# DLRM interaction tower: one padded spread triple, another order of the first loads, and second-turn weight work moved between lookups

## The chip, the cores and the metric

The kernel runs on one core of one Trainium2 chip. The metric is the device time of one execution in microseconds (us). Before the change it took 362.34 us, the median of 3 runs (361.57 to 365.01).

## The reference

A batch of 2048 samples has 26 table indices each and 128 dense features. The 26 looked-up rows and the dense row make 27 vectors of 128; all 351 pairwise dot products are taken, and a small network follows. Cut to what matters:

```python
e = jnp.stack([tbl_t[ids[:, t]] for t in range(26)], axis=1)        # (2048, 26, 128)
combined = jnp.concatenate([dense[:, None, :], e], axis=1)          # 27 vectors
inter = jnp.einsum('bfd,bgd->bfg', combined, combined)[:, iu0, iu1] # pairs f < g
h = jnp.concatenate([dense, inter, dense], axis=1)                  # 607 columns
h = jnp.maximum(h @ W_top1 + b_top1, 0.0)                           # 512
h = jnp.maximum(h @ W_top2 + b_top2, 0.0)                           # 256
y = h @ W_top3
```

All is float32. Most products are made of three faster ones: each operand is split into a rounded high part and the low rest.

## The kernel before, in words

The samples go in 8 turns of 256, each in two halves `b` of 128. The order of the work on each engine is written out by hand; engines meet only in semaphores.

- **Lookups** (`look_up`). Ten small tables stay on chip. For lookup `u` the indices are spread over all partitions (`spread_ids`, ACT, into the bank `psI`), DVE compares them with the row numbers (`make_onehot`, L523), and PE multiplies the table's high and low parts with the one-hot matrix (L329, L330). ACT moves the result to `vecT` (`move_lookup`, L698). There are three one-hot buffers and two banks, so lookup `u` needs `move_lookup(u - 2)`, and one-hot `u` needs lookup `u - 3`.
- **Gathers**. The other 16 tables are fetched by indirect DMAs that POOL issues, 16 per half and turn, four to a pack (L297). PE transposes a pack (`transpose`, L345), ACT or DVE moves it to `vecT` (`pack`).
- **Pair products** (`gram`, L367). One matmul per pair of samples; ACT and DVE copy the result to `gsb`, 27 rows per half. Then nine DMAs, one per triple of columns, spread it over the partitions of `terms` (`spread_triple`, L211). Triple `t` takes `HEIGHT[t]` rows of 1536 bytes; offsets are sums of the heights, and behind them stands one bias row.
- **Network**. ACT makes `terms_high` (`high_terms`, L739), DVE makes `terms_low` (`low_terms`, L575), and PE runs layers 1 to 3 for the turn before, between the work of the present turn. In a turn PE's order is lookups 0 to 6, transposes of packs 0 and 1 of half 0, lookup 7, packs 2 and 3, lookups 8 and 9, first chunk of layer 1 for the turn before, pair products of half 0, the other chunks, transposes of half 1 with layer 2 between them, pair products of half 1, layer 3.

Three places matter here.

**Start.** SP loads the indices of the first gathers, then the ten tables of 512 KB, then the rest. ACT issues the first indices in three DMAs (128, 384 and 768 KB; `FIRST_IDS`). The first four tables are used unsplit in turn 0, so that PE needs only their load (L326). The others (4 to 9 first) must be split: `high_item` (L680) and `raw_to_bank` (L690) on ACT, then `low_table` (L548) on DVE, which alternates with the one-hots.

**Turn 1** (`one_turn(1, True, True)` on ACT and DVE). The four blocks of the layer-1 weights and the layer-2 weights are split here: `high_item` (L680), `weights_to_bank` (L731), `low_weights` (L562), `high_second_weights` (L735) and `low_second_weights` (L566). SP sends `load_dense` and the index loads for turn 2 only when both `low_terms` are done (`sp.wait_ge(low_ready, turn * 2)`). ACT's `move_dense` waits for the first, its `spread_ids(2, 0)` for the second, and the last `move_lookup` stands behind both.

**End.** For half 1 of turn 7 the nine triples are dealt to three queues: SP triples 4, 7, 8, ACT triples 5, 6, POOL triples 0 to 3. PE meanwhile runs 28 filler matmuls (L477), then waits for `high_last_pairs` (L748), and finishes the network (L483 to L488, L400 to L409).

Of the kernel before, what the change touches and what calls it, by code (L numbers as in the profile page):

```python
# [15 lines left out]
LOOKUPS = len(LOOKUP_TABLES)  # L16
BLOCKS = 8
HOTS = 3
# [19 lines left out]
PLACE_SAMPLE = [64 * (p // 64) + 32 * (p % 2) + p % 64 // 2 for p in range(P)]  # L38


HEIGHT = [2, 5, 8, 11, 14, 17, 20, 23, 26]
TRIPLES = len(HEIGHT)
OFFSET = [sum(HEIGHT[:t]) for t in range(TRIPLES)]

# [15 lines left out]
RAW = 4  # L60
# [4 lines left out]
def build(nc, dense_t, gather_ids, lookup_ids, gather_tables, lookup_tables, w_terms, w2, b2, w3, out):  # L65
# [4 lines left out]
    with ExitStack() as ctx:  # L70
# [91 lines left out]

        SPREAD = 16 * TRIPLES

        ACT_TRIPLES, POOL_TRIPLES = [5, 6], [0, 1, 2, 3]
        SP_TRIPLES = [t for t in range(TRIPLES) if t not in ACT_TRIPLES + POOL_TRIPLES]

        block = ctx.enter_context(nc.Block())

# [35 lines left out]
        def ids_to_partitions(queue, turn, u, n, to):  # L205
            return queue.dma_start(to, lookup_ids[turn, :, u:u + n, :])

        def spread_triple(queue, b, t, done=None):

            flat = "p j s -> p (j s)"  # L210
            queue.dma_start(terms[OFFSET[t]:OFFSET[t] + HEIGHT[t], b, 0:COLS, :].rearrange(flat),  # L211
                            gsb[ROWS * b:ROWS * b + HEIGHT[t], COLS * t:COLS * (t + 1), :].rearrange(flat))\
                 .then_inc(spread_in[b] if done is None else done, 16)

        @block.sync
        def _(sp):
# [18 lines left out]
                    spread_triple(sp, b, t)  # L235

            sp.dma_start(idx[:, 0:2, :], gather_ids[:, 0:2, :]).then_inc(idx_in[0], 16)
            for n in (0, 1, 4, 2, 5, 3, 6, 7, 8, 9):
                load_table(sp, n)
            load_dense(0)  # L240
            sp.dma_start(idx[:, 2:, :], gather_ids[:, 2:, :]).then_inc(idx_in[1], 16)
# [269 lines left out]
        def _(dve):  # L511
# [45 lines left out]
            def low_weights(j):  # L557
                n = LOOKUPS + j
                _, high, low = item(n)
                dve.wait_ge(item_high, SPLIT_AT[n] + 1)  # L560
                dve.wait_ge(raw_in_bank, SPLIT_AT[n] + 1)
                dve.tensor_tensor(low, psM[:, j % 2, :], high.bitcast(fp32), ALU.subtract).then_inc(item_low, 1)  # L562
# [10 lines left out]
            def low_terms(m, b):  # L573
                dve.wait_ge(high_ready, m * 2 + b + 1)
                dve.tensor_tensor(terms_low[:, b, :, :], terms[:, b, :, :], terms_high[:, b, :, :].bitcast(fp32),  # L575
                                  ALU.subtract).then_inc(low_ready, 1)
# [31 lines left out]
            def one_turn(turn, more, first=False):  # L608
                for u in range(HOTS, LOOKUPS - 1):
                    make_onehot(turn, u)  # L610
                    if first and u % HOTS == HOTS - 1:
                        for j in ((0, 1) if u == 2 * HOTS - 1 else (2, 3)):
                            low_weights(j)
                if first:
                    make_onehot(turn, LOOKUPS - 1)
                low_terms(turn - 1, 0)
                low_terms(turn - 1, 1)
                if first:
                    low_second_weights()
                else:  # L620
                    make_onehot(turn, LOOKUPS - 1)
                if more:
                    make_onehot(turn + 1, 0)
                low_h1(turn - 1, 0)
                if more:
                    make_onehot(turn + 1, 1)
                gram(turn, 0, 0)
                if not more:
                    gram(turn, 0, 1)
                low_h1(turn - 1, 1)  # L630
                if more:
                    gram(turn, 0, 1)
                low_h1(turn - 1, 2)
                low_h1(turn - 1, 3)
                for k in V_PACKS[1]:
                    pack(turn, 1, k)
                if more:
                    make_onehot(turn + 1, 2)
                if not more:
                    low_terms(turn, 0)  # L640
                    dve.wait_ge(high_ready, TURNS * 2)
                    low_last(COLS, TERMS)
                for r in range(2):
                    gram(turn, 1, r)
# [11 lines left out]
        def _(act):  # L656
# [110 lines left out]
                act.dma_start(out[:, bass.ds(m * SPAN, SPAN)], y).then_inc(y_stored, 16)  # L767

            act.sem_inc(y_stored, 16)
            for n, (u, end) in enumerate(FIRST_IDS):  # L770
                ids_to_partitions(act, 0, u, end - u, first_ids[:, u:end, :]).then_inc(first_ids_in[n], 16)

            act.wait_ge(first_ids_in[0], 16)
            act.activation(psM[:, 0, 0:SPAN], first_ids[:, 0, :], ACT.Copy).then_inc(first_ids_spread, 1)
# [36 lines left out]
            spread_ids(1, 2)  # L811
            gram(0, 1, 1, True)
            act.wait_ge(constants_in, 16 * 2)
            for n in range(LOOKUPS, ITEMS):
                high_item(n)

            def one_turn(turn, more, first=False):
                for u in range(MID):
                    move_lookup(turn, u)
                    if u % 2 == 0 and 3 <= u // 2 + 2 < COUPLES:  # L820
                        spread_ids(turn, u // 2 + 2)
                    if first and u == 1:
                        weights_to_bank(0)
                        weights_to_bank(1)
                    if first and u == 3:
                        high_second_weights()
                if first:
                    weights_to_bank(2)
                    weights_to_bank(3)
                high_terms(turn - 1, 0)  # L830
                high_terms(turn - 1, 1)
                pack(turn, 0, 0)
                pack(turn, 0, 1)
                move_lookup(turn, MID)
                if more:
                    spread_ids(turn + 1, 1)
                for k in range(2, PACKS):
# [100 lines left out]
```

## Time and profile before

| | |
|---|---|
| median of 3 runs | 362.34 us |
| profiled execution | 362.77 us |
| its span | 359.9 us |
| PE, DVE, ACT, POOL busy | 342.4, 264.4, 196.9, 247.9 us |
| one-hot (L523) | 79 times, 2283 ns |
| indirect gather (L297) | 256 times, 957 ns |
| mean granted clock of PE | 0.995 |

The span runs from the first to the last instruction; the profiled execution has 2.9 us more around it. POOL's gathers follow one another with gaps of 0.3 us that the profile calls issue. In all rows the time counts from the start of the span.

### The profile page before, as it was taken

How to read it: one execution, taken by the hardware profiler on the slowest of the kernel's cores; microseconds unless marked ns; L12 is line 12 of the kernel's file. 1: busy time of each engine (PE TensorE's matmuls, PEld its weight loads, DVE VectorE, ACT ScalarE, POOL GpSimd, SP SyncE). 2: the span in 40 equal slices, each digit the busy share in tenths (PEclk: the TensorE clock that was granted, in tenths of full speed). 3: DMA queues.
4: the chain of work that ended last, by engine and by line, in shares of the span. 5: the costliest groups of instructions: out<-in, count | busy, mean ns of one | idle time of the engine just before them, and what ended most of it. 6: DMA issues, size and time to landing. Idle time of an engine off the chain costs nothing.

```text
span 359.9 us, 10356 instructions
## 1 busy us (share of the span) xinstructions
PE 342.4 (95%) x4242; PEld 328.4 (91%) x4242; DVE 264.4 (73%) x221; ACT 196.9 (55%) x358; POOL 247.9 (69%) x267
## 2 busy tenths in 40 slices
PE   8978878979999999999999999999999999999967
PEld 7877778879999999999999999999999999999966
DVE  7799788968599666977599667976598767945411
ACT  2699888654537544574547544574447444555412
POOL 6777777777777777777777777777777777771010
PEclk9999999999999999999999999999999999999989
DMA  7995424342333423352333423352433423221000
GB/s 285 389 368 163 110 60 112 97 132 74 105 99 74 137 68 97 94 153 52 103 105 74 131 64 98 93 153 56 104 102 81 123 66 99 66 63 28 15 22 0
DMA packets 22268, 38.85 MB, mean 108 GB/s; under 512 B 6660, under 2 KB 11500, under 8 KB 22252
## 3 DMA queue, kind: packets, MB, share of 16 engines
q0 software_dynamic: 8320, 16.83, 18.4%
q1 hardware_dynamic: 13436, 20.44, 17.7%
q10 hardware_dynamic: 496, 1.38, 1.0%
q8 instruction: 8, 0.13, 0.2%
q14 instruction: 8, 0.07, 0.1%
HBM read 35.52 MB, written 0.01 MB: 99 GB/s over the span
## 4 chain that ended last, share of the span: by engine, by line
PE 77%; DVE 6%; ACT 6%; DMA 6%; issue 3%; SPq 2%; POOL 0%; DVEq 0%; ACTq 0%; POOLq 0%
PE psT L329 18%; PE psT L330 17%; PE psT L367 8%; PE psG L367 8%; PE psM L384 4%; PE psG L345 3%; PE psM L389 3%; PE psM L385 3%; PE psT L345 3%; DVE onehot L523 3%; DMA raw_table<-tbl 3%; DMA terms<-gsb 2%; PE psM L400 2%; PE psM L409 2%; PE psM L401 2%
## 5 line engine op out<-in xcount | busy, mean ns | idle before, releaser
L297 POOL DMA_INDIRECT rows<-tbl,idx x256 | 245.0, 957 | 79.3 <-issue 75.6
L523 DVE TENSOR_TENSOR onehot<-psI,row_number 128x2048 fp32r<-128x2048 f32 x79 | 177.4, 2283 | 30.5 <-PE psT L330 16.2
L329 PE MATMUL psT<-onehot,table_high 128*128 128x256 f32 x608 | 149.4, 287 | 3.6 <-DVE onehot L523 2.2
L330 PE MATMUL psT<-onehot,table_low 128*128 128x256 f32 x608 | 146.8, 283 | 0.0
L329 PEld LDWEIGHTS psT<-onehot,table_high 128*128 128x128 f32 x608 | 116.3, 191 | 7.4 <-issue 3.6
L330 PEld LDWEIGHTS psT<-onehot,table_low 128*128 128x128 f32 x608 | 116.5, 192 | 0.0
L698 ACT ACTIVATE vecT<-psT 128x256 f32<-128x256 f32 x80 | 50.5, 633 | 59.4 <-PE psT L330 59.3
L367 PE MATMUL psT<-vecT 128*64 128x54 f32 x1024 | 33.2, 223 | 5.1 <-ACT vecT L698 3.6
L367 PEld LDWEIGHTS psT<-vecT 128*64 128x64 f32 x1024 | 31.2, 138 | 7.4 <-issue 4.0
L367 PE MATMUL psG<-vecT 128*64 128x54 f32 x1024 | 32.8, 222 | 0.0
L367 PEld LDWEIGHTS psG<-vecT 128*64 128x64 f32 x1024 | 31.3, 138 | 0.0
L719 ACT ACTIVATE gsb<-psT 27x432 f32<-27x432 f32 x32 | 16.7, 521 | 22.2 <-PE psT L367 22.0
L384 PE MATMUL psM<-terms_high,w_high 128*128 128x256 f32 x112 | 28.6, 288 | 0.0
L385 PE MATMUL psM<-terms_high,w_low 128*128 128x256 f32 x112 | 27.9, 282 | 0.0
L581 DVE SCALAR_TENSOR_TENSOR h_low<-psM,h_high 128x256 fp32r<-128x256 f32 x30 | 12.7, 423 | 20.4 <-ACT h_high L752 20.2
L501 DVE COPY gsb<-psT 27x432 f32<-27x432 f32 x32 | 19.4, 606 | 9.4 <-PE psT L367 8.9
L752 ACT ACTIVATE h_high<-psM 128x256 fp32r<-128x256 f32 x30 | 11.5, 384 | 26.3 <-PE psM L389 22.7
L672 ACT ACTIVATE psI<-ids 128x512 f32<-128x512 int32 x35 | 23.5, 672 | 2.2 <-DMA ids<-lookup_ids 2.1
L719 ACT ACTIVATE gsb<-psG 27x432 f32<-27x432 f32 x32 | 16.7, 520 | 11.8 <-PE psG L367 11.6
L384 PEld LDWEIGHTS psM<-terms_high,w_high 128*128 128x128 f32 x112 | 21.3, 190 | 0.4
L385 PEld LDWEIGHTS psM<-terms_high,w_low 128*128 128x128 f32 x112 | 21.3, 190 | 0.0
L711 ACT ACTIVATE vecT<-psG 128x512 f32<-128x512 f32 x32 | 21.2, 734 | 0.0
(82 smaller groups left out, 400.3 us busy)
## 6 DMA issues: line engine op xcount, KB each, us to landing
ids<-lookup_ids SPq DMA_DIRECT2D x35, 256.0 KB
raw_table<-tbl SPq DMA_DIRECT2D x10, 512.0 KB, 11.0
rows<-tbl,idx POOLq DMA_INDIRECT x256
raw_w<-w_terms SPq DMA_DIRECT2D x5, 256.0 KB, 12.9
terms<-dense_t SPq DMA_DIRECT2D x8, 128.0 KB
first_ids<-lookup_ids ACTq DMA_DIRECT2D x1, 768.0 KB, 8.6
terms<-gsb SPq DMA_DIRECT2D x16, 39.0 KB
terms<-gsb SPq DMA_DIRECT2D x16, 34.5 KB
```

The lines of the kernel that those rows point to most:

```text
L297: pool.indirect_dma_start(out=rows[b][:, s, :], out_offset=None, in_=table, in_offset=bass.IndirectOffsetOnAxis(ap=idx[:, 2 * turn + b, s: ...
L329: pe.matmul(o, table_high[u][:, k, :], hot, start=k == 0, stop=False)
L330: last = pe.matmul(o, table_low[u][:, k, :], hot, start=False, stop=k == BLOCKS - 1)
L345: last = pe.transpose(pack_bank(b, k)[:, s * P:(s + 1) * P], rows[b][:, k * PACK + s, :], ident[:, :])
L367: last = pe.matmul(gram_banks(r)[64 * t:64 * t + 64, h, g * 2 * VECTORS:(g + 1) * 2 * VECTORS], vecT[:, at:at + 2, :].rearrange("d s v -> ...
L384: pe.matmul(o, w1_high[:, j, w], terms_high[:, :, j, :], start=j == 0, stop=False)
L385: pe.matmul(o, w1_low[:, j, w], terms_high[:, :, j, :], start=False, stop=False)
L523: dve.tensor_tensor(onehot[u % HOTS][:, :, :], (psM[:, 0, 0:SPAN] if first and u == 0 else psI[n][:, u % 2, :]) .unsqueeze(1).to_broadcast ...
L672: act.activation(psI[q % 2][:, 0:n, :], ids[q % 2][:, 0:n, :], ACT.Copy).then_inc(ids_spread[q % 2], 1)
L698: act.activation(vecT[:, :, 1 + GATHERS + u], psT[:, u % 2, 0:SPAN], ACT.Copy)\
L711: act.activation(*pack_places(b, k), ACT.Copy).then_inc(moved, 1)
L719: last = move_gram(lambda to, of: act.activation(to, of, ACT.Copy), b, r, q)
```

## The change

- `HEIGHT[7]` is 24 where it was 23. All offsets behind it move by one, and the bias row is row 127. The added row carries products whose weights are zero.
- The last spread is dealt anew: ACT triples 6, 4 (20 and 14 rows), SP triples 5, 8, 7 (17, 26 and 24 rows). POOL keeps triples 0 to 3.
- First loads: SP loads tables 0, 4, 1, then the third index block (768 KB), then 5, 2, 6, 3, 7, 8, 9. ACT issues only the first two index blocks.
- Turn 1 on ACT: the four `high_item` of the weights no longer stand in one row ahead of the turn, but two behind lookup 0's move and two behind lookup 3's; `high_second_weights` goes from behind move 3 to behind move 5; `weights_to_bank(2)` and `(3)` go from ahead of `high_terms` to behind move 7.
- Turn 1 on DVE: `low_weights(2)` and `(3)` go from ahead of the last one-hot to behind it, and both `low_terms` go from behind that one-hot to ahead of it.

```diff
-HEIGHT = [2, 5, 8, 11, 14, 17, 20, 23, 26]
+HEIGHT = [2, 5, 8, 11, 14, 17, 20, 24, 26]
...
-        ACT_TRIPLES, POOL_TRIPLES = [5, 6], [0, 1, 2, 3]
-        SP_TRIPLES = [t for t in range(TRIPLES) if t not in ACT_TRIPLES + POOL_TRIPLES]
+
+        ACT_TRIPLES, POOL_TRIPLES, SP_TRIPLES = [6, 4], [0, 1, 2, 3], [5, 8, 7]
...
+
+        def load_first_ids(queue, n):
+            u, end = FIRST_IDS[n]
+            ids_to_partitions(queue, 0, u, end - u, first_ids[:, u:end, :]).then_inc(first_ids_in[n], 16)
...
-            for n in (0, 1, 4, 2, 5, 3, 6, 7, 8, 9):
+            for n in (0, RAW, 1):
+                load_table(sp, n)
+            load_first_ids(sp, 2)
+            for n in (5, 2, 6, 3, 7, 8, 9):
                 load_table(sp, n)
...
-                    if first and u % HOTS == HOTS - 1:
-                        for j in ((0, 1) if u == 2 * HOTS - 1 else (2, 3)):
-                            low_weights(j)
-                if first:
-                    make_onehot(turn, LOOKUPS - 1)
+                    if first and u == 2 * HOTS - 1:
+                        low_weights(0)
+                        low_weights(1)
                 low_terms(turn - 1, 0)
                 low_terms(turn - 1, 1)
+                make_onehot(turn, LOOKUPS - 1)
                 if first:
+                    low_weights(2)
+                    low_weights(3)
                     low_second_weights()
-                else:
-                    make_onehot(turn, LOOKUPS - 1)
...
-            for n, (u, end) in enumerate(FIRST_IDS):
-                ids_to_partitions(act, 0, u, end - u, first_ids[:, u:end, :]).then_inc(first_ids_in[n], 16)
+            load_first_ids(act, 0)
+            load_first_ids(act, 1)
...
-            for n in range(LOOKUPS, ITEMS):
-                high_item(n)
 
             def one_turn(turn, more, first=False):
                 for u in range(MID):
...
+                    if first and u in (0, 3):
+                        for j in ((0, 1) if u == 0 else (2, 3)):
+                            high_item(LOOKUPS + j)
                     if first and u == 1:
                         weights_to_bank(0)
                         weights_to_bank(1)
-                    if first and u == 3:
+                    if first and u == 5:
                         high_second_weights()
-                if first:
-                    weights_to_bank(2)
-                    weights_to_bank(3)
...
                 move_lookup(turn, MID)
+                if first:
+                    weights_to_bank(2)
+                    weights_to_bank(3)
```

ACT at the entry of turn 1, before. The first row splits the four weight blocks; L698 is `move_lookup`, L731 `weights_to_bank`, L672 `spread_ids`, L735 the layer-2 weights, L739 `high_terms`, L711 `pack`.

```order
L680 ACTIVATE w_high<-raw_w 128x512 x4
L698 ACTIVATE vecT<-psT 128x256 x2
L731 ACTIVATE psM<-raw_w 128x512 x2
L698 ACTIVATE vecT<-psT 128x256
L672 ACTIVATE psI<-ids 128x512
L698 ACTIVATE vecT<-psT 128x256
L735 ACTIVATE w_high<-raw_w 128x1024
L698 ACTIVATE vecT<-psT 128x256
L672 ACTIVATE psI<-ids 128x512
L698 ACTIVATE vecT<-psT 128x256 x2
L731 ACTIVATE psM<-raw_w 128x512 x2
L739 ACTIVATE terms_high<-terms 128x512 x2
```

The same place on ACT, now, where line numbers are six higher (L704 is `move_lookup`).

```order
L704 ACTIVATE vecT<-psT 128x256
L686 ACTIVATE w_high<-raw_w 128x512 x2
L704 ACTIVATE vecT<-psT 128x256
L737 ACTIVATE psM<-raw_w 128x512 x2
L704 ACTIVATE vecT<-psT 128x256
L678 ACTIVATE psI<-ids 128x512
L704 ACTIVATE vecT<-psT 128x256
L686 ACTIVATE w_high<-raw_w 128x512 x2
L704 ACTIVATE vecT<-psT 128x256
L678 ACTIVATE psI<-ids 128x512
L704 ACTIVATE vecT<-psT 128x256
L741 ACTIVATE w_high<-raw_w 128x1024
```

The first move now stands ahead of any weight work, and two of the four blocks come three lookups later.

DVE in the later part of turn 1, before: one-hots (L523), `low_weights` (L562), `low_terms` (L575), layer-2 weights (L566).

```order
L562 TENSOR_TENSOR w_low<-psM,w_high 128x512 x2
L523 TENSOR_TENSOR onehot<-psI,row_number 128x2048 x3
L562 TENSOR_TENSOR w_low<-psM,w_high 128x512 x2
L523 TENSOR_TENSOR onehot<-psI,row_number 128x2048
L575 TENSOR_TENSOR terms_low<-terms,terms_high 128x512 x2
L566 TENSOR_TENSOR w_low<-raw_w,w_high 128x1024
```

The same place on DVE, now.

```order
L569 TENSOR_TENSOR w_low<-psM,w_high 128x512 x2
L530 TENSOR_TENSOR onehot<-psI,row_number 128x2048 x3
L582 TENSOR_TENSOR terms_low<-terms,terms_high 128x512 x2
L530 TENSOR_TENSOR onehot<-psI,row_number 128x2048
L569 TENSOR_TENSOR w_low<-psM,w_high 128x512 x2
L573 TENSOR_TENSOR w_low<-raw_w,w_high 128x1024
```

`low_terms`, for which SP waits, has moved ahead of the last one-hot and of the second pair of `low_weights`.

## Rows read from the trace of the kernel before

**Rows 1.** Stretches: length, busy PE, PEld, DVE, ACT, POOL, clock, DMA share, GB/s.

```profile
52.46:79.85 27.39, 23.45 (x189) 22.52 (x189) 22.30 (x16) 19.34 (x36) 20.99 (x22) 1.00 0.41 110
97.72:120.25 22.53, 22.53 (x191) 22.40 (x192) 18.07 (x11) 12.72 (x24) 17.02 (x19) 1.00 0.40 104
120.25:138.06 17.81, 17.81 (x337) 16.85 (x337) 13.21 (x17) 8.40 (x17) 13.26 (x15) 1.00 0.34 90
```

**Rows 2.** Waits of PE, 52 to 98 us: total, times, longest.

```profile
PE psT L367 <- ACT vecT L698: 2.2, 1, 2.2
PE psT L329 <- ACT vecT L698: 1.1, 1, 1.1
```

**Rows 3.** Timeline of ACT in turn 1: start, length, operation, idle before it.

```profile
54.66 2.19 ACT L680 ACTIVATE w_high<-raw_w 128x512 fp32r<-128x512 f32 x4
...
77.66 0.63 ACT L704 ACTIVATE vecT<-terms 128x128 f32<-128x128 f32 x2 [2.62 <-DMA terms<-dense_t]
78.63 0.60 ACT L672 ACTIVATE psI<-ids 128x512 f32<-128x512 int32 x1 [0.33 <-DMA ids<-lookup_ids]
```

**Rows 4.** Timeline of DVE in turn 1.

```profile
62.11 1.28 DVE L562 TENSOR_TENSOR w_low<-psM,w_high 128x512 fp32r<-128x512 f32 x2
63.30 6.68 DVE L523 TENSOR_TENSOR onehot<-psI,row_number 128x2048 fp32r<-128x2048 f32 x3
...
73.29 1.29 DVE L575 TENSOR_TENSOR terms_low<-terms,terms_high 128x512 fp32r<-128x512 f32 x2
```

**Rows 5.** Timeline of the SP queue in turn 1.

```profile
74.61 0.39 SPq L224 DMA_DIRECT2D terms<-dense_t  x1
75.03 4.55 SPq L206 DMA_DIRECT2D ids<-lookup_ids  x3
```

**Rows 6.** Timeline of ACT at the start.

```profile
11.33 1.06 ACT L680 ACTIVATE table_high<-raw_table 128x1024 fp32r<-128x1024 f32 x1 [4.42 <-DMA raw_table<-tbl]
...
17.63 1.06 ACT L680 ACTIVATE table_high<-raw_table 128x1024 fp32r<-128x1024 f32 x1 [0.73 <-DMA raw_table<-tbl]
```

**Rows 7.** Timeline of DVE at the start.

```profile
13.40 1.23 DVE L548 TENSOR_TENSOR table_low<-psM,table_high 128x1024 fp32r<-128x1024 f32 x1 [2.49 <-ACT psM L690]
...
20.07 1.22 DVE L548 TENSOR_TENSOR table_low<-psM,table_high 128x1024 fp32r<-128x1024 f32 x1
```

**Rows 8.** Timeline of PE at the start.

```profile
13.88 7.17 PE L326 MATMUL psT<-onehot,raw_table 128*128 128x256 f32 x32 [0.31 <-ACT vecT L698]
```

**Rows 9.** Stretch at the start, columns as in the first group.

```profile
2.30:17.60 15.30, 14.99 (x69) 13.21 (x69) 11.68 (x7) 7.97 (x11) 11.26 (x12) 1.00 1.00 382
```

**Rows 10.** Timeline of POOL: last gather of turn 1 and of turn 7.

```profile
83.07 0.95 POOL L297 DMA_INDIRECT rows<-tbl,idx  x1 [0.30 <-issue]
...
324.71 0.94 POOL L297 DMA_INDIRECT rows<-tbl,idx  x1 [0.30 <-issue]
```

**Rows 11.** Stretch behind that gather of turn 1, columns as in the first group.

```profile
85.40:85.95 0.55, 0.55 (x7) 0.55 (x6) 0.09 (x1) 0.38 (x1) 0.38 (x1) 1.00 0.00 0
```

**Rows 12.** Timeline of PE: transposes of packs 2 and 3, turn 1.

```profile
89.72 1.04 PE L345 MATMUL psT<-ident,rows 128*128 128x128 f32 x8
```

**Rows 13.** Chain of waits, spreads of turn 7: start, length, what.

```profile
333.47 2.98 DMA terms<-gsb
...
342.85 4.22 DMA terms<-gsb
```

**Rows 14.** Stretches at the end, columns as in the first group.

```profile
334.90:335.20 0.30, 0.30 (x13) 0.30 (x12) 0.00 (x0) 0.23 (x1) 0.00 (x0) 1.00 0.46 118
335.45:336.00 0.55, 0.55 (x26) 0.55 (x24) 0.00 (x0) 0.00 (x0) 0.00 (x0) 1.00 0.07 25
346.20:347.10 0.90, 0.00 (x0) 0.00 (x0) 0.00 (x0) 0.00 (x0) 0.00 (x0) 1.00 0.00 0
347.73:351.14 3.41, 3.41 (x16) 3.41 (x17) 0.96 (x2) 0.38 (x1) 0.00 (x0) 0.50 0.00 0
```

**Rows 15.** Timeline of PE: restart behind the last spread.

```profile
347.73 0.58 PE L483 MATMUL psM<-terms_high,w_high 128*128 128x256 f32 x1 [3.01 <-ACT terms_high L748]
```

## The prediction

> **What bounds the kernel now.** I first read the busy shares of the page: PE is busy 95%, so only a wait of PE can be won, or a wait must be kept off it. Then I cut the span into stages [rows 1]. From lookups to pair products PE takes 22.53 us in turn 2, all of it busy; the rest of that turn takes 17.81, so a steady turn is 40.34 us, bound by PE, and an edit to another engine wins nothing in it. The same stage takes 27.39 us in turn 1, with 23.45 busy. Who PE waited for there [rows 2]: moves of ACT, 1.1 us near lookup 2 and 2.2 us ahead of the pair products. The start is next [rows 6 to 8], then the chain at the end, where the last spread takes 4.22 us to land [rows 13] and PE restarts after 3.01 us of nothing [rows 15]. Last comes the engine that hardly shows: POOL issues its gathers one behind the other, and never waits for PE long enough to matter. From the last gather of turn 1 to that of turn 7 are (324.71 - 83.07) / 6 = 40.27 us a turn [rows 10], 0.07 less than PE's.
>
> **Turn 1.** All times here are on the clock of the trace before. The four splits of weights (2.19 us) ahead of the first move go [rows 3]: the move starts at 54.66 and not at 56.88, so the 1.1 us stall goes. Per lookup PE takes 1.92 us (22.53 for ten lookups, 16 transposes and a 1.65 us chunk), and one one-hot takes 2.2 [rows 4]. A new stall of 0.9 comes at lookup 6: its one-hot ends at about 61.4 + 1.3 + 2.2 = 64.9 (61.4 is the 62.11 of the trace less the 0.7 that PE's first stall had cost DVE), since two `low_weights` (1.28) still stand ahead, while PE is ready at 64.0. Lookup 7 ends at 69.5, the transposes at 70.6 (0.3 late, for ACT's `high_terms` and packs), lookup 8 at 72.5, lookup 9 at 74.6, the chunk of layer 1 at 76.2. The one-hot of lookup 9 ends at 72.6, the second `low_weights` at 73.9, in time for that chunk.
>
> The 2.2 us stall is a chain: `low_terms` ends at 74.58 [rows 4], only then SP issues the dense load and the indices [rows 5], they land at 77.66 and 78.6, and the last move stands behind both on ACT [rows 3]. `low_terms` now stands ahead of the last one-hot and ends at 70.4. The loads land at 73.5 and 74.4, and the last move ends at 75.4, before PE's 76.2. The two `weights_to_bank` put behind move 7 (1.2 us) delay packs 2 and 3, which have 3 us to spare. So the pair products start at 76.2 instead of 79.85: **3.6 us**. What remains (0.9 and some tenths) is DVE's extra work.
>
> **Start.** Before, table 4 is the third, behind 2.90 MB with the indices, and ACT has it at 11.33; the seventh, at 4.97 MB, at 17.63 [rows 6]: 0.33 MB/us, against 382 GB/s with the gathers in [rows 9]. By that slope the new order has table 4 (1.59 MB) at 7.4, table 5 (3.42) at 12.9, table 2 (3.95) at 14.5, and table 3 at 17.6. DVE waits 2.49 us for table 4's copy before 13.40 [rows 7]; that goes. The next limit is table 5: 12.9 + 1.06 + 1.0 for ACT's two copies, then 1.2 and a one-hot of 2.2, so the split that stood at 20.07 [rows 7] stands at 18.3: 1.8 us. Against it, table 2 comes later, and PE starts lookup 2 at 14.5 rather than 13.88 [rows 8]. But behind the unsplit lookups PE waits for DVE anyway, and the 0.6 is absorbed within two lookups. At the end of turn 0 the last gather of half 1 lands only about 0.7 us before its use, so I keep **1.4** of the 1.8.
>
> **POOL's cap.** 1.4 + 3.6 = 5.0 us, but the gathers do not move: nothing in the change touches POOL before turn 7's end. The gather of 83.07 has its data in by 85.4 [rows 10, 11]. From a quiet DMA to a landing are 0.9 us for POOL's queue (346.2 to 342.85 + 4.22) [rows 13, 14], so it lands at about 86.2. PE's eight transposes begin at 89.72, the last four at 90.25 [rows 12]. That leaves 4.0 us, after which PE waits for POOL. The later turns give nothing back, since PE's turn is the longer one by 0.07. So start and turn 1 together: **4.0 us**, the cap rather than the sum. The bounds are 3.6 (start worth nothing) and 5.0 (the rows land sooner than I think).
>
> **Steady turns.** One row more in one of nine DMAs: 0. SP waits long in each turn, and the cover is PE's 40.34.
>
> **End.** In the spread of half 0 the share of the DMA engines is 0.46 while the 26-row triple moves, and 0.07, about one engine of 16, for the next half microsecond [rows 14]. One transfer is thus run by a single engine, and the chain waits 2.98 us for the last one [rows 13]. No row shows a 24-row triple. The bounds are: like the 26-row one (0.3 us of packets) or like the one that fills an engine (23 x 61 ns = 1.4 us, an estimate from 1536 bytes at 25 GB/s [rows 14]). I take the first, since the rows with many engines are the ones on either side in size that are even. The Trainium skill (DMA: Bandwidth & Descriptors, on why a DMA increments its semaphore by 16) says that a copy uses the largest number of engines up to 16 that divides its row count; by it 23 and 17 rows go to one engine, 24 to twelve and 26 to thirteen. By that page 17 rows would stay on one engine, and the backlog shrinks by 21 rows of 40; the sum is the same. The trace agrees in so far as one engine is busy at 0.07; which transfer it works on no row says.
>
> For half 0 of turn 7 the terms land about 0.7 us sooner, DVE is free sooner, and its last copy ends 0.45 sooner; past that PE's own pair products hold it. For half 1 the tail of one-engine packets goes: quiet at 346.2 becomes quiet at about 344.9, so 1.3 us. Together the restart comes at 345.95 instead of 347.73: **1.8 us**. PE then stands idle for 1.2 us behind its fillers, not 3.01. Behind 3.01 the granted clock was 0.50 for 3.41 us, that is 1.2 GHz instead of 2.4 [rows 14, 15]. Behind the 2.2 us wait of turn 1 it stayed at 1.00 [rows 1, 2]. So the clock holds, and 3.41 us at half rate, worth up to 1.7, cost about **1.6** less. End: 3.4 us.
>
> **Sum.** 4.0 + 1.8 + 1.6 = 7.4 us against the profiled execution's own 362.77: 355.4. The median of the runs is 0.43 below that execution, so I predict 355.0.
>
> **Rivals.**
>
> - Forecast as above, give or take 1 us: 355.0, chance 0.52.
> - The gathers do not cap: 354.0, chance 0.10. For it speaks that their landing is my estimate; against, that all 256 start without regard to PE.
> - The clock falls all the same, or the last landing is held by POOL's own 11-row DMA: 356.6 to 357.4, chance 0.16. For it speaks the 4.22 us, which was POOL's DMA in the chain [rows 13].
> - The padding does nothing, because 24 rows go to one engine too: no gain at the end, 362.34 - 4.0 = 358.3, chance 0.11.
> - The start loses: table 2 or 3 so late that PE misses 2 us that it does not get back: 3.6 - 2 + 3.4 = 5.0, 357.3, chance 0.07.
> - Slower: with everything in SP's queue, that queue may get only the share it has beside ACT's, about half of 382 GB/s. Then table 3 (4.97 MB less ACT's 0.5) lands at 2.3 + 4.5 / 0.19 + 1 = 27 us, PE starts lookup 3 at 27 rather than 17.45, over 9 us late, and two gaps over 3 us cost 1.6 of clock each: 355.0 + 9.6 + 3.2 = 367.8, less what no longer applies, near 368. It turns to a loss once table 3 comes more than 7 us late. Against it: from 2.3 to 17.6 us the DMA share is 1.00 [rows 9], and of the 5.0 MB before table 3 SP's queue brought 3.7, so it was not held to half. Chance 0.04.
>
> **Range and chances.** 353.6 to 358.4 takes in the forecast, the uncapped case, the clock and the padding case; about 0.15 stays out. A difference of under 1% (3.6 us) is no change here. Faster by over 1% (below 358.7) holds the forecast and most others: 0.86. Within 1%: 0.10. Slower: 0.04.
>
> **What would show it.** On ACT the first table copy starts near 7.4 instead of 11.33, and DVE's 2.49 us wait is gone. In turn 1 the dense load no longer stops ACT, and PE waits under 0.3 us ahead of its pair products. PE waits for gathered rows in the transposes of half 1, 0.5 to 1 us in turns 0 and 1; if it waits there in every turn, POOL has become the bound. The spread of half 0 has no stretch at 0.07, the last landing is about 2.5 us after its issue, and the granted clock stays 1.00 to the end. Wrong would be: a clock of 0.50 behind the fillers, one-engine stretches behind the 24-row DMA, or lookup 2 of turn 0 later than 15.

## The result: 353.52 us, 2.6% faster

| | before | changed |
|---|---|---|
| median of 4 runs each, side by side | 362.57 us (361.57 to 365.01) | 353.52 us (352.89 to 354.01) |
| ratio | | 0.974 (0.9688 to 0.9792) |
| profiled execution, its span, its clock | 362.77, 359.94, 0.995 | 352.89, 351.07, 1.000 |

The forecast was 355.0 us, 353.6 to 358.4. The direction and the places were right. The median lies 0.08 us under the low end; a second set of six runs of the same kernel, below, has its median at 353.98, inside it. The profiled execution is the fastest of the ten, 0.63 us under the median of its own set, and the marks below are its marks. The marks on PE's path, in the two profiled executions:

| mark | before | changed | gain so far |
|---|---|---|---|
| pair products of half 1, turn 0 | 48.11 | 46.44 | 1.67 |
| pair products of half 0, turn 1 | 79.85 | 74.70 | 5.15 |
| pair products of half 0, turn 2 | 120.18 | 115.04 | 5.14 |
| pair products of half 1, turn 7 | 334.86 | 329.72 | 5.14 |
| restart behind the last spread | 347.73 | 340.33 | 7.40 |
| end of the span | 359.94 | 351.07 | 8.87 |
| whole execution | 362.77 | 352.89 | 9.88 |

### The profile page after: what moved, and what is told of

Same layout as the page of the kernel before. It is cut to its first block, busy times and chain, and to the rows that moved or that the text cites. A ratio compares the mean times of both kernels' runs of the same rounds, so it can differ in the third digit from the quotient of the medians.

```text
span 351.1 us, 10355 instructions
## 1 busy us (share of the span) xinstructions
PE 340.6 (97%) x4242; PEld 327.1 (93%) x4242; DVE 264.2 (75%) x221; ACT 197.7 (56%) x358; POOL 247.2 (70%) x267
## 4 chain that ended last, share of the span: by engine, by line
PE 87%; DVE 6%; ACT 4%; issue 2%; DMA 1%; POOL 1%; DVEq 0%; POOLq 0%; ACTq 0%
PE psT L336 18%; PE psT L337 17%; PE psT L374 9%; PE psG L374 9%; PE psM L391 4%; PE psT L333 4%; DVE onehot L530 4%; PE psM L396 4%; PE psM L392 4%; PE psT L352 4%; PE psG L352 3%; PE psM L407 2%; PE psM L408 2%; PE psM L409 2%; PE psM L416 2%
## 5 line engine op out<-in xcount | busy, mean ns | idle before, releaser
L704 ACT ACTIVATE vecT<-psT 128x256 f32<-128x256 f32 x80 | 51.0, 638 | 60.4 <-PE psT L337 57.6
```

The lines of the kernel that those rows point to most:

```text
L704: act.activation(vecT[:, :, 1 + GATHERS + u], psT[:, u % 2, 0:SPAN], ACT.Copy)\
```

## The profile after

**Turn 1.** First the stretches, which answer to [rows 1], columns as there.

```profile
50.96:74.77 23.81, 23.10 (x190) 22.56 (x192) 22.66 (x16) 18.89 (x35) 18.02 (x20) 1.00 0.47 122
92.57:115.11 22.54, 22.54 (x191) 22.41 (x192) 18.13 (x11) 12.97 (x24) 17.06 (x19) 1.00 0.39 103
115.11:132.92 17.81, 17.81 (x337) 16.85 (x337) 13.14 (x17) 8.41 (x17) 13.54 (x15) 1.00 0.34 94
```

The stage of turn 1 takes 23.81 us and not 27.39; turn 2 is what it was. Whom PE still waits for in turn 1, against [rows 2]:

```profile
PE psT L336 <- DVE onehot L530: 0.6, 1, 0.6
```

Both moves of ACT are gone from the list. The one-hot of lookup 6 has come in, as forecast, 0.6 us and not 0.9. ACT next, against [rows 3]: start, length, operation, idle before it.

```profile
53.23 0.63 ACT L704 ACTIVATE vecT<-psT 128x256 f32<-128x256 f32 x1 [0.31 <-issue]
...
72.19 0.68 ACT L710 ACTIVATE vecT<-terms 128x128 f32<-128x128 f32 x2
72.90 0.60 ACT L678 ACTIVATE psI<-ids 128x512 f32<-128x512 int32 x1
73.44 0.63 ACT L704 ACTIVATE vecT<-psT 128x256 f32<-128x256 f32 x1
```

The first move stands ahead of the splits. The 2.62 us that ACT waited for the dense load are gone, and the last move ends at 74.07, 0.6 us ahead of PE's pair products. The reason stands on DVE and in SP's queue, against [rows 4, 5]:

```profile
67.64 1.28 DVE L582 TENSOR_TENSOR terms_low<-terms,terms_high 128x512 fp32r<-128x512 f32 x2
68.84 2.28 DVE L530 TENSOR_TENSOR onehot<-psI,row_number 128x2048 fp32r<-128x2048 f32 x1
71.04 1.27 DVE L569 TENSOR_TENSOR w_low<-psM,w_high 128x512 fp32r<-128x512 f32 x2
72.24 1.21 DVE L573 TENSOR_TENSOR w_low<-raw_w,w_high 128x1024 fp32r<-128x1024 f32 x1
```

```profile
68.95 0.38 SPq L228 DMA_DIRECT2D terms<-dense_t  x1
```

`low_terms` ends at 68.92, and SP issues the dense load 0.03 us later. It was 74.61.

**Start.** ACT, then DVE, then PE, against [rows 6 to 8].

```profile
7.30 1.06 ACT L686 ACTIVATE table_high<-raw_table 128x1024 fp32r<-128x1024 f32 x1 [0.34 <-DMA raw_table<-tbl]
...
12.82 1.06 ACT L686 ACTIVATE table_high<-raw_table 128x1024 fp32r<-128x1024 f32 x1 [0.96 <-DMA raw_table<-tbl]
```

```profile
10.88 1.22 DVE L555 TENSOR_TENSOR table_low<-psM,table_high 128x1024 fp32r<-128x1024 f32 x1
...
18.24 1.21 DVE L555 TENSOR_TENSOR table_low<-psM,table_high 128x1024 fp32r<-128x1024 f32 x1
```

```profile
14.23 6.07 PE L333 MATMUL psT<-onehot,raw_table 128*128 128x256 f32 x27 [0.37 <-issue]
```

Table 4 was forecast for 7.4, table 5 for 12.9, the split for 18.3 and lookup 2 for 14.5. One slope in MB/us from two rows of the old order placed four marks of the new one to 0.3 us.

**POOL's gathers.** The forecast said that they do not move. Against [rows 10]:

```profile
73.19 1.09 POOL L304 DMA_INDIRECT rows<-tbl,idx  x1 [0.30 <-issue]
...
82.08 0.94 POOL L304 DMA_INDIRECT rows<-tbl,idx  x1 [0.30 <-issue]
...
323.95 0.94 POOL L304 DMA_INDIRECT rows<-tbl,idx  x1 [0.30 <-issue]
```

Turn 1's last gather starts at 82.08 and not at 83.07. PE waited 0.20 us for gathered rows in turn 0 and not at all in turn 1, where 0.5 to 1 us had been forecast for each.

**End.** The chain (start, length, what), then PE's restart, then three stretches, against [rows 13 to 15].

```profile
337.24 2.43 DMA terms<-gsb
...
339.76 0.53 ACT terms_high L754
```

```profile
340.33 0.39 PE L490 MATMUL psM<-terms_high,w_high 128*128 128x256 f32 x1 [0.75 <-ACT terms_high L754]
```

```profile
338.85:339.30 0.45, 0.45 (x6) 0.45 (x5) 0.00 (x0) 0.00 (x0) 0.00 (x0) 1.00 0.00 0
340.33:343.74 3.41, 3.41 (x28) 3.41 (x29) 1.39 (x3) 0.77 (x2) 0.00 (x0) 1.00 0.00 0
```

The last landing takes 2.43 us, not 4.22. PE stands idle for 0.75 us, not 3.01. In the 3.41 us behind its restart it runs 28 matmuls at a granted clock of 1.00, where it ran 16 at 0.50.

## The experiments

All are timed beside the kernel before, in one set of runs each: 362.86 us (23 runs) beside the first four, 362.82 (13) beside the next four, 362.70 (17) beside e9 to e11, 363.01 (11) beside e12.

**e1: the kernel before with only the height 24.**

```diff
-HEIGHT = [2, 5, 8, 11, 14, 17, 20, 23, 26]
+HEIGHT = [2, 5, 8, 11, 14, 17, 20, 24, 26]
```

> The kernel before with HEIGHT[7] = 24 alone (old dealing of the last spread: SP 4, 7, 8, ACT 5, 6). One-engine theory: a 23-row copy runs on one DMA engine and a 24-row copy on many, so in both spreads of turn 7 the stretch at a DMA share of 0.07 goes; PE's gap ahead of its restart falls from 3.0 us to 0.8 to 1.2, the granted clock stays 1.00, and the span is 3.4 to 3.7 us shorter (about 359 against 362.6). Rival, the padding does nothing by itself and the dealing does it: the gap stays at 3.0 us and the time at 362.6.

Measured: 360.29 us, ratio 0.9933 (0.99 to 0.9966). Waits of PE at the end:

```profile
PE psM L483 <- ACT terms_high L748: 0.9, 1, 0.9
```

From the last pair products to the restart are 348.99 - 338.22 = 10.77 us; before, 347.73 - 334.86 = 12.87. One row more in one of nine copies is worth 2.1 us to the restart. The profiled execution had two stretches of half clock elsewhere (48.12 and 82.25), so its whole time is no measure of the edit. The median is 2.6 us under that of the kernel before, where 3.4 to 3.7 were expected; behind the restart the profiled clock is 1.00.

**e2: only the order of the first loads.**

```diff
-            for n in (0, 1, 4, 2, 5, 3, 6, 7, 8, 9):
+            for n in (0, RAW, 1):
+                load_table(sp, n)
+            load_first_ids(sp, 2)
+            for n in (5, 2, 6, 3, 7, 8, 9):
```

> The kernel before with the new order of the first loads alone. Start theory: the pair products of turn 0 begin at 38.1 instead of 39.97 and turn 1 begins 1.5 us sooner, nothing of it is given back: 1.5 us, about 361.1. Cap theory (gathers fixed in time, 4.0 us of slack): the same, since 1.5 is under the slack. Rival, the start alone is swallowed by turn 1, where the dense load and the ids wait for SP: 362.6.

Measured: 361.19 us, ratio 0.9964 (0.9932 to 0.9995). Pair products of half 1 of turn 0 at 46.28 (before 48.11), those of half 0 of turn 1 at 77.71 (79.85). So the start brings 1.8 us to the end of turn 0, the whole of what I had forecast for DVE, not the 1.4 that I kept.

**e3: only the moves in turn 1.**

```diff
-            for n in range(LOOKUPS, ITEMS):
-                high_item(n)
...
+                    if first and u in (0, 3):
+                        for j in ((0, 1) if u == 0 else (2, 3)):
+                            high_item(LOOKUPS + j)
...
                 low_terms(turn - 1, 1)
+                make_onehot(turn, LOOKUPS - 1)
                 if first:
+                    low_weights(2)
+                    low_weights(3)
```

> The kernel before with the moved weight work of turn 1 alone. Turn-1 theory: pair products of turn 1 at 76.2 instead of 79.85, 3.6 us, about 359.0. Theory on the gathers (POOL's gathers are stretched where two vector operations with both inputs in SBUF run one behind the other, and these now stand apart): the last gather of turn 1 starts about 0.6 us sooner than 83.07 though nothing on POOL changed. Rival, gathers fixed in time: it starts at 83.07.

Measured: 359.05 us, ratio 0.9881 (0.9838 to 0.9924). Pair products at 76.37, 3.48 us sooner; the forecast was 76.2. PE's wait for the one-hot of lookup 6 is 0.65 us, at 65.05. All moves of turn 1 were made at once, so the share of each is read from the waits and not tested alone. The last gather starts at 82.47, 0.6 us sooner as the second theory said; but it starts at 82.42 in e1 and at 82.31 in e2, where DVE's order is the old one, so this is no proof of that theory.

**e4: only which queue has which triple.**

```diff
-        ACT_TRIPLES, POOL_TRIPLES = [5, 6], [0, 1, 2, 3]
-        SP_TRIPLES = [t for t in range(TRIPLES) if t not in ACT_TRIPLES + POOL_TRIPLES]
+        ACT_TRIPLES, POOL_TRIPLES, SP_TRIPLES = [6, 4], [0, 1, 2, 3], [5, 8, 7]
```

> The kernel before with the new dealing of the last spread alone (SP 5, 8, 7, ACT 6, 4; HEIGHT[7] stays 23). One-engine theory: the 17- and the 23-row copies still share one DMA engine, and the 23-row one is now issued last on SP, so nothing is won: 362.3 to 363.0, gap of PE 3.0 us or more, clock 0.50 behind it. Rival, the order of the queues does it: the gap falls under 2.2 us, the clock stays and the time is 359.

Measured: 362.99 us, ratio 0.9996 (0.997 to 1.0022). The tail of the last spread, in stretches:

```profile
346.50:347.00 0.50, 0.00 (x0) 0.00 (x0) 0.00 (x0) 0.00 (x0) 0.00 (x0) 1.00 0.07 20
347.00:347.50 0.50, 0.00 (x0) 0.00 (x0) 0.00 (x0) 0.00 (x0) 0.00 (x0) 1.00 0.07 25
347.50:348.00 0.50, 0.00 (x0) 0.00 (x0) 0.00 (x0) 0.00 (x0) 0.00 (x0) 1.00 0.06 22
```

The share is that of about one engine of 16 (0.07) for 1.5 us, while PE does nothing. The same rows dealt anew to the queues bring 0.3 us to the restart (12.52 us behind the last pair products), which no time shows.

**e6: the changed kernel with heights 18 and 23 in place of 17 and 24.**

```diff
-HEIGHT = [2, 5, 8, 11, 14, 17, 20, 24, 26]
+HEIGHT = [2, 5, 8, 11, 14, 18, 20, 23, 26]
```

> The changed kernel with the spare row in triple 5 instead of triple 7 (HEIGHT 18 and 23 instead of 17 and 24). One-engine theory: now the 17-row copy has gone from the single engine and the 23-row one is there, issued last on SP, so the stretch at a DMA share of 0.07 behind the last issue comes back, 1.4 us less what lies beside POOL's own copy: PE's gap 1.5 to 2.2 us instead of 0.75, about 354.5 and more where the clock falls. Rival, any spare row serves, or only the total of rows counts: 353.5.

Measured: 356.82 us, ratio 0.9838 (0.9759 to 0.9916), 3.3 us over the changed kernel. The chain and PE's wait:

```profile
338.99 3.68 DMA terms<-gsb
```

```profile
PE psM L490 <- ACT terms_high L754: 2.4, 1, 2.4
```

The number of rows that are moved is the same as in the changed kernel, so this is the form, not the size. From the last pair products (331.04) to the restart (343.33) are 12.29 us, where the changed kernel takes 340.33 - 329.72 = 10.61. The wait is over the 1.5 to 2.2 us that were expected, and the time too. The half clock came back as well, for 3.41 us at 344.81.

**e5: the changed kernel with six fillers behind the last pair products and not 28.**

```diff
-WARM = 28
+WARM = 6
```

> The changed kernel with 6 filler matmuls instead of 28 ahead of PE's restart, so that the gap grows from 0.75 us to about 3.5 with nothing else changed. Clock theory (a long gap lets the granted clock fall, and the rows behind run at 0.50 for 3.41 us): the restart comes at the same time, and restart to end takes 12.2 us instead of 10.7: about 355.0. Rival, the fall in the kernel before came from something else than the gap: 353.5.

Measured: 355.15 us, ratio 0.9798 (0.972 to 0.9876). In the profiled execution, PE's wait and the stretch behind it:

```profile
PE psM L490 <- ACT terms_high L754: 3.4, 1, 3.4
```

```profile
340.90:344.30 3.40, 3.32 (x27) 3.32 (x28) 1.41 (x3) 0.79 (x3) 0.00 (x0) 1.00 0.00 0
```

That one kept 1.00 behind 3.4 us of nothing (span 351.7); the other four show a mean clock of 0.995 and spans of 353.1 to 353.5. The changed kernel has 0.995 in one run of ten, this one in four of five. The idle stretch of PE makes a fall likely. It does not decide one.

**e7 and e8: the changed kernel and the kernel before, each with four memsets on POOL ahead of turn 1's gathers.**

```diff
+                    for n in range(4):
+                        pool.memset(spare[:, :], 0.0).then_inc(spare_set, 1)
+                        pool.wait_ge(spare_set, n + 1)
```

> The changed kernel with four memsets of a spare tile (640 columns each, 2 to 3 us together) on POOL ahead of the gathers of turn 1; all else is the same. Cap theory (after start and turn 1 have gained 5.1 us, PE follows the gathers with no slack: the last pack of turn 1 lands near 85.1 and is used at 85.1): PE waits for rows in the transposes of half 1 and the time rises by what the memsets take, to about 355.5 to 356.5. Rival, there are still some us of slack: 353.5, as the changed kernel.

> The kernel before with the same memsets on POOL ahead of the gathers of turn 1. Cap theory: the kernel before has 4 us of slack there (rows land at 86.2, used at 90.25), so 2 to 3 us cost nothing: 362.0 to 363.5. Rival, gathers bound the kernel before too: 365 to 366.

Measured, e7: 356.84 us, ratio 0.9834 (0.9753 to 0.9914); e8: 362.55 us, ratio 1.0005 (0.9964 to 1.0047). POOL in e7, then PE's waits of turn 1 in e7, then in e8:

```profile
42.86 2.72 POOL L301 MEMSET spare<- 128x640 f32 x4
46.13 0.95 POOL L309 DMA_INDIRECT rows<-tbl,idx  x1 [0.55 <-POOL spare L301]
```

```profile
PE psT L357 <- DMA rows<-tbl,idx: 3.3, 1, 3.3
```

```profile
PE psT L372 <- ACT vecT L703: 2.2, 1, 2.2
```

In e7 the last gather of turn 1 starts at 85.43, 3.35 us later than in the changed kernel, and PE waits 3.3. In e8 it starts at 85.54, 2.5 us later than before, and neither PE's waits nor the time shows it. The slack was at least 2.5 us and is now next to nothing: the cap is there, at the place that the forecast named. The profiled execution of e7 also fell to half clock for 6.83 us at 87.01, so its own time (358.55) holds more than the wait.

**e9: triples dealt to shorten POOL's queue.**

```diff
-        ACT_TRIPLES, POOL_TRIPLES, SP_TRIPLES = [6, 4], [0, 1, 2, 3], [5, 8, 7]
+        ACT_TRIPLES, POOL_TRIPLES, SP_TRIPLES = [6, 4, 3], [2, 1, 0], [5, 8, 7]
```

> The changed kernel with its nine triples of a spread dealt anew: ACT's queue takes 6, 4 and 3 (20, 14 and 11 rows), POOL's 2, 1 and 0 (8, 5 and 2 rows), SP's as changed. In the changed kernel PE waited 0.75 us before it restarted, for the rows of POOL's last triple (11 rows, 2.43 us from issue to landing, the fourth of four issues). Theory 'the last queue ends the tail': POOL issues three instead of four and its last is small, so the gap falls to 0.0 to 0.3 us, the restart comes about 0.5 us sooner, and the time is 353.0 against the changed kernel's 353.5 (0.9735 to 0.974 of the kernel before). Rival 'ACT's third issue delays its own split of the terms': ACT's high_terms of the last turn wait behind an issue of about 1.7 us in turn 7 and in every turn; then the gap stays at 0.7 or grows by up to 1 us, time 353.5 to 354.5. Every turn between keeps 40.3 us under both.

Measured: 353.55 us, ratio 0.9733 (0.9689 to 0.9777). PE's last wait is 0.53 us, down by 0.2 where 0.45 to 0.75 were expected: the chain now ends in ACT's third DMA, issued at 337.08 for 0.77 us and landed 2.81 us after that. The median is 0.4 us under that of e11, less than the spread of either.

**e11: the changed kernel again, beside e9.**

> The changed kernel once more, beside the others on one chip. Theory 'falls by chance': its span takes two values, 351.1 to 351.3 where the granted clock is 1.000 and 352.1 to 352.3 where it is 0.995, and the median is 353.0 to 353.7; the kernel before spreads over 361.5, 363.1 and 364.8 with clocks of 0.995, 0.991 and 0.986. Rival 'the first median was luck': over 354.0. The gap at the restart is 0.75 and turn 1's last gather starts at 82.1 within 0.3.

Measured: 353.98 us (353.43 to 355.25, 6 runs), ratio 0.975 (0.9704 to 0.9796), every run at a clock of 1.00. Here the forecast of 82.1 for the last gather missed. DVE, then POOL, then PE's wait:

```profile
71.91 1.21 DVE L573 TENSOR_TENSOR w_low<-raw_w,w_high 128x1024 fp32r<-128x1024 f32 x1
```

```profile
72.23 1.72 POOL L304 DMA_INDIRECT rows<-tbl,idx  x1 [0.30 <-issue]
...
83.02 0.95 POOL L304 DMA_INDIRECT rows<-tbl,idx  x1 [0.30 <-issue]
```

```profile
PE psT L352 <- DMA rows<-tbl,idx: 0.8, 1, 0.8
```

It is the same program as in the profile after, and the gather that meets the subtraction of the second layer's weights takes 1.72 us, not 1.09. With about 0.1 us more lost at an earlier gather beside `low_terms`, and a start of the turn's gathers 0.1 us later, this makes most of the 0.94 us between 82.08 and 83.02, and PE waits for rows. The theory on the spans missed too: the clock is 1.00 in all six runs, but their spans are 351.6 to 352.4, not 351.1 to 351.3. So it is not the clock that makes them longer than the first.

When the rows are in can be read here, since PE waits for them. Two stretches, at the last packets of that gather and behind them:

```profile
85.10:85.30 0.20, 0.00 (x0) 0.00 (x0) 0.00 (x0) 0.20 (x1) 0.12 (x1) 1.00 0.05 8
85.30:85.50 0.20, 0.00 (x0) 0.00 (x0) 0.00 (x0) 0.20 (x2) 0.00 (x0) 1.00 0.00 0
```

The DMA engines are quiet from 85.3 on, and PE's last four transposes start at 85.64, 2.62 us behind the start of the last gather. In e5, e6, e7 and e9, where PE waits too, it is 2.60 to 2.63 us.

The gain at the pair products of half 1 is 92.83 - 88.36 = 4.47 us in turn 1, but 334.86 - 330.99 = 3.87 in turn 7 (5.14 in the other execution). The other 0.60 us go in turns 2 to 4. In turn 2 a gather beside `low_terms` is stretched:

```profile
109.30 1.41 POOL L304 DMA_INDIRECT rows<-tbl,idx  x1 [0.30 <-issue]
...
123.54 0.95 POOL L304 DMA_INDIRECT rows<-tbl,idx  x1 [0.30 <-issue]
```

From 83.02 to 123.54 are 40.52 us, more than PE's turn of 40.34. The last four transposes of turn 2 start at 126.16, again 2.62 us behind the last gather, and turns 3 and 4 go the same way (2.62 and 2.68). So for three turns POOL was the bound.

**e10: the kernel before with five more subtractions of two inputs in SBUF.**

```diff
+                for n in range(5):
+                    dve.tensor_tensor(spare[:, :], raw_w2[:, 0:2, :], w2_high[:, 0:2, :].bitcast(fp32), ALU.subtract)\
+                       .then_inc(again, 1)
+                    dve.wait_ge(again, n + 1)
```

> The kernel before with five more subtractions on DVE (128x512, both inputs in SBUF, about 0.65 us each by the 1.22 us of the 128x1024 one, result used by nothing) ahead of the second layer's low weights at 74.5, in a stretch where DVE afterwards waits 3.5 us for ids. Theory 'two inputs in SBUF hold up POOL's gathers': each of the three or four gathers that run beside them takes 1.3 to 1.4 us instead of 0.94, so turn 1's last gather starts at 84.2 to 84.8 instead of 83.07; since the kernel before has at least 2.9 us of slack there (its rows were no later needed when POOL was held for 2.7 us), the time stays 362.6 within 0.4%. Rival 'the stretched gathers of turn 1 are chance or DMA': gathers stay at 0.94 on median with the same one or two stretched, last gather at 83.1 within 0.3, same time.

Measured: 363.45 us, ratio 1.0017 (0.9985 to 1.0049). DVE, then POOL:

```profile
76.36 3.59 DVE L569 TENSOR_TENSOR spare<-raw_w,w_high 128x512 f32<-128x512 f32 x5
79.98 1.23 DVE L572 TENSOR_TENSOR w_low<-raw_w,w_high 128x1024 fp32r<-128x1024 f32 x1
```

```profile
76.09 1.17 POOL L299 DMA_INDIRECT rows<-tbl,idx  x1 [0.30 <-issue]
77.57 1.02 POOL L299 DMA_INDIRECT rows<-tbl,idx  x1 [0.30 <-issue]
78.89 1.15 POOL L299 DMA_INDIRECT rows<-tbl,idx  x1 [0.30 <-issue]
80.34 1.69 POOL L299 DMA_INDIRECT rows<-tbl,idx  x1 [0.30 <-issue]
```

Four gathers in a row are stretched. The first had begun beside the last `low_terms`, which ends at 76.44; the next two began beside added subtractions, where the kernel before has no stretched gather, so the subtractions do it. But each of the three loses 0.1 to 0.2 us and not 0.4. The last, beside the one long subtraction, loses 0.75, and ends at 82.03, 0.82 after that instruction (81.21). The last gather came at 83.58, not 84.2 to 84.8: my price per overlap was wrong, it goes by what is left of the single instruction.

**e12: e9 with that subtraction in four instructions.**

```diff
-                dve.tensor_tensor(w2_low[:, :, :], raw_w2[:, :, :], w2_high[:, :, :].bitcast(fp32), ALU.subtract)\
-                   .then_inc(w2_low_ready, 1)
+                for k in range(CHUNKS1):
+                    dve.tensor_tensor(w2_low[:, k, :], raw_w2[:, k, :], w2_high[:, k, :].bitcast(fp32), ALU.subtract)\
+                       .then_inc(w2_low_ready, 1)
```

> The changed kernel with triples dealt 6,4,3 / 2,1,0 / 5,8,7 and the second layer's low weights subtracted in four instructions of 128x256 (about 0.37 us each, 1.4 to 1.5 us in all) instead of one of 128x1024 (1.21 us). Seen so far in the changed kernel's turn 1: the gather that began beside the single subtraction took 1.09 us in one execution and 1.72 and 1.73 in two others, and in those two the last gather of the turn started at 83.02 and 83.05 instead of 82.08 and PE waited 0.8 us for rows at 85.6 instead of not at all; spans 352.4 and 352.0 against 351.1, clock 1.00 in all three. Theory 'a gather waits out the one two-input instruction that it meets': with four short ones no gather of turn 1 takes over 1.35 us, the last starts at 82.1 to 82.6, the wait for rows at 85.6 is 0 to 0.35 us, and the time is 352.7 to 353.2, its spans within 0.8 us of each other at clock 1.00. Rival 'it is held for as long as such inputs are read, however cut' : a gather of 1.7 to 1.9 us remains, last gather at 83.0, wait 0.8, time 353.5 to 353.8.

Measured: **352.94 us** (352.64 to 353.82, 6 runs), ratio 0.9719 (0.968 to 0.9759); its four runs at a clock of 1.00 have spans of 350.8 to 351.2. DVE, then POOL:

```profile
72.26 1.42 DVE L574 TENSOR_TENSOR w_low<-raw_w,w_high 128x256 fp32r<-128x256 f32 x4
```

```profile
73.21 0.96 POOL L304 DMA_INDIRECT rows<-tbl,idx  x1 [0.30 <-issue]
...
81.98 0.94 POOL L304 DMA_INDIRECT rows<-tbl,idx  x1 [0.30 <-issue]
```

No gather of turn 1 takes over 1.0 us, the last starts at 81.98, and PE waits for no rows in turn 1. It is the fastest version here, 0.6 us under the first median of the changed kernel and 1.0 under the second. The intervals of the ratios overlap, so that gain rests on one trace: no stretched gather and no wait for rows in turn 1, and the smaller last wait of e9. The first trace of the changed kernel has no wait for rows in turn 1 either, without this edit.

## Why the prediction was right, and where it was not

**Turn 1: right.** Forecast 3.6 us, alone (e3) 3.48, in the changed kernel 5.15 - 1.67 = 3.5. The chain `low_terms`, SP's queue, dense load, ACT's last move was the cause.

**Start: right in its marks, low in what is kept.** 1.67 us and, alone, 1.8 against 1.4.

**The step that failed: POOL's cap, that is "the gathers do not move", and so 4.0 rather than 5.0 us.** That there is a cap was right (e7, e8). Three of its terms were wrong.

First, the landing. I took the rows to land at 86.2, with 0.9 us from a quiet DMA to the landing, borrowed from the copies of the last spread. Where PE waits for rows it starts 2.62 us behind the last gather, so 83.07 gives 85.69. PE's last four transposes stood at 90.15 in the trace, so the slack was 4.46 us, not 4.0, and e11 gained 4.47 in turn 1.

Second, the start of the last gather. It is not fixed. POOL's gathers wait for no engine, but one that begins beside a DVE instruction with two inputs in SBUF is stretched, and whether it meets one differs from execution to execution. The profiled executions that have the changed start and turn 1, with nothing added on POOL:

| execution | last gather of turn 1 | PE's wait for rows, turn 1 | gain, half 1 of turn 7 |
|---|---|---|---|
| e12 (with the quarters) | 81.98 | none | 5.11 |
| after | 82.08 | none | 5.14 |
| e5 | 82.71 | 0.75 | 4.54 |
| e11 | 83.02 | 0.79 | 3.87 |
| e9 | 83.05 | 0.79 | 3.97 |
| e6 | 83.17 | 0.78 | 3.82 |

With DVE's old order it starts anywhere from 82.31 (e2) and 82.42 (e1) to 83.07 (before) and 83.12 (e4). So the change did not move it by an amount of its own, as far as these traces show.

Third, the later turns. I put them at nothing, since PE's turn was longer than POOL's by 0.07 us. In e11 turns 2 to 4 cost 0.60 us, since stretched gathers made POOL's turn the longer one.

So 3.87 us in e11 against 4.0 is in part luck: 0.5 too little for the landing and 0.6 that later turns took. In the profile after, the gather came early enough for the uncapped sum, 5.1 against 5.0. My rival for this (354.0, chance 0.10) named the landing as its reason. That is 0.5 of the 1.1 us; the rest is the moved gather, for which I looked only at what POOL waits on and not at what it shares.

**The end: right mechanism, one term too small.** Of the forecast's 1.8 us, 0.45 were to come from POOL's issue sooner behind half 1's pair products: 341.18 - 334.86 = 6.32 us became 335.56 - 329.72 = 5.84, 0.48. The rest, 1.3, was the one-engine tail: 4.22 us became 2.43, 1.8. I had taken 21 rows of 61 ns. Together the restart came 2.26 us sooner relative to the pair products, against 1.8. e1, e4 and e6 show that the height does it (2.1, 0.3, and back), and that the stretch of one engine's share goes with 24 rows, which no row of before could tell. The sign for the spread of half 0, no stretch near 0.07, was less clean: two half microseconds there still have a share of 0.05 (from 328.50 and from 330.00). The trace does not name the engine of a packet, so why the last landing gained 1.8 and not 1.3 is open.

**The clock at the end: right size, wrong certainty.** From restart to end are 10.74 us and not 12.21, 1.47 against 1.6. But I wrote that the clock falls behind 3.01 us and holds behind 2.2. In 64 executions of the kernel before, beside the experiments, it is a matter of chance: mean clock 1.00 in one (span 357.9), 0.995 in 25 (median span 359.5), 0.991 in 23 (361.0), 0.986 in 15 (363.0). In the profiled ones each step down is 3.41 us at half rate (in e3 and e7 two of them run together, 6.83 us); by the spans it costs 1.5 to 2.0 us. Of the six profiled executions with the 2.2 us wait of turn 1 still there (before, e1, e2, e4, e8, e10) five fell right behind it, and only that of before passed at 1.00 [rows 1, 2]; of the eight without it only e7 fell in turn 1, in its 3.3 us of waiting for rows. The changed kernel had nine of ten runs at 1.00. So taking out that wait also took away falls that the one profile of before did not show. What decides a fall stays open: e9 and e12, with a last wait of only 0.5 us, have five runs of twelve at 0.995.

**The base.** The profiled execution of before had 362.77 - 359.94 = 2.83 us around its span; the changed kernel has 1.82, and the median of the 64 runs of before is 1.85. I subtracted the gains from that execution and took off 0.43 for the median, so 0.6 us of the miss were in the base. With that, the 2.1 us by which the profiled execution (352.89) beat the forecast are 1.14 of the cap, 0.46 of the end and 0.6 of the base, less 0.13 of the clock. In e11 (354.17) the 0.8 us are 0.44 of the end and 0.59 of the base, less 0.13 each of the clock and of start and turn 1.

**Rivals.** Slower through a starved queue: no, table 5 came at 12.82. The start loses: no, lookup 2 began at 14.23 and the start brought 1.67 us. The padding does nothing: no (e1). A held last landing or a fallen clock: neither.

## What to carry to other kernels

An engine that waits for nothing can still be held: before a cap is called fixed, look at the lengths of its instructions, not only at its waits, and see what runs beside the long ones. Where one queue of small transfers ends a stage, look for stretches in which the DMA share is one engine's; a padded row costs less than such a tail. And a single profile shows one draw of the clock, of the meetings between engines and of the time around the span: take the base from several runs' spans before sums are made against it. A landing time borrowed from another queue's copies is an estimate; read it where the waiting engine truly waits.

## What the hardware showed that I had not expected

A gather on POOL (0.94 us) that begins beside a DVE subtraction or sum with both inputs in SBUF ends 0.81 to 0.83 us after the end of that one instruction. This holds for each of the 96 stretched gathers (over 1.05 us) behind turn 0 in the fourteen traces: in before 73.47 + 1.34 = 74.81 against an end of 73.98, in e11 72.23 + 1.72 = 73.95 against 73.12, in the profile after 73.19 + 1.09 = 74.28 against 73.45. So it costs what is left of that instruction, from nothing to its whole length, by where the two happen to meet: 0.15 us for one execution and 0.78 for the next of the same program (1.21 us long), and 0.02 for the one gather that met quarters of 0.42 us. Behind turn 0 no gather without such an instruction beside it took over 0.96 us, the one-hots and `low_weights` included, which have one input in PSUM.

The other way round nearly nothing is lost. DVE's `low_terms` takes 0.68 us, and 0.68 to 0.72 when a gather is under way. Four of them took 0.75, and there a gather had begun 0.02 to 0.03 us behind them and kept its 0.94. One of the four, in e2 (the row has two `low_terms`, elsewhere 1.28 us together):

```profile
71.20 1.35 DVE L582 TENSOR_TENSOR terms_low<-terms,terms_high 128x512 fp32r<-128x512 f32 x2
71.83 0.94 POOL L304 DMA_INDIRECT rows<-tbl,idx  x1 [0.30 <-issue]
```

The Trainium skill (SBUF — State Buffer, Who interferes with whom) says that a DVE instruction with two SBUF inputs contends with a GpSimd instruction that reads SBUF, and that issue order decides which of two blocks. By that rule the gather would be held because it reads its indices from SBUF; the traces agree with the block, its end and the part that order plays, and no run here tells that it is the indices that it waits to read.
